# Relu mixtures of experts: the tiles of both batch halves in one TensorE pipeline

## What was changed

The two halves' 30 tiles go through one pipeline of 33 steps. All routing comes ahead of it. The unread products have three quarters of the columns and number 26, then 18 behind a wait for the first half's scattered rows, and 10 between the halves. The second bias, a FP32 row times a row of ones, becomes one product of K = 3: three bf16 rows that add up to the FP32 bias, made once at the start by GpSimd. Adding the first half's results and the next stage's norms move to late steps. GpSimd's two memsets for the scan stage stand one ahead of each gather.

```diff
-CONSTS, LATER = 16 * 10, 16 * 17
+CONSTS, LATER = 16 * 11, 16 * 17
 CP = 32
 SLOTS = 4
-KEEP = 44
+KEEP = (26, 18, 10)
+B2_STEPS = 9
...
+        b2p = sb("b2p", [P, E, D], BF16)
+        low_rows = sb("low_rows", [P, 1])
...
             if st["ready"]:
-                before = []
-                first = {n: [t(w, NTB - 1)] for n, w in enumerate(tasks_of(st))}
-                first.update({3 + n: [t(w, 1)] for n, w in enumerate(ROUTED)})
-                first[7] = [t("rweights", 0), t("rweights", 1)]
+                before = [t(w, NTB - 1) for w in tasks_of(st)] + [t(w, 1) for w in ROUTED]
             else:
                 before = [t(w, g) for g in range(NTB // B) for w in tasks_of(st)] + [t(w, 0) for w in ROUTED] + \
-                         [t(w, g) for g in range(NTB // B, NTB) for w in tasks_of(st)] + [t(ROUTED[0], 1)]
-                first = {n: [t(w, 1)] for n, w in enumerate(ROUTED[1:])}
-                first[5] = [t("rweights", 0), t("rweights", 1)]
-            second = {5 + i: [t("add", i)] for i in range(HT)}
+                         [t(w, g) for g in range(NTB // B, NTB) for w in tasks_of(st)] + [t(w, 1) for w in ROUTED]
+            along = {5: [t("rweights", 0), t("rweights", 1)]}
+            along.update({NTL + 11 + n: [t("add", 2 * n), t("add", 2 * n + 1)] for n in range(HT // 2)})
             if nxt:
-                second.update({5 + HT + n: [(nxt, w, g) for w in tasks_of(nxt)] for n, g in enumerate(range(NTB // B))})
-            return before, (first, second)
+                along.update({NTL + 11 + HT // 2 + n: [(nxt, w, g) for w in tasks_of(nxt)] for n, g in enumerate(range(NTB // B))})
+            return before, along
...
+            sp.dma_start(b2w[0:NPART], t_in["b2"].partition_broadcast(NPART)).then_inc(consts_in, 16)
...
-            e.wait_ge(relu_weights_in, 48 * (st["half"] // B + 1))
+            e.wait_ge(relu_weights_in, 32 * (st["half"] // B + 1))
+            e.wait_ge(pool_step, B2_STEPS)
             e.wait_ge(MX["y_read"], len(gelus) * NTB * E)
-            for b in range(B):
-                q = st["half"] + b
-                of = {}
-                at_least(e, RT["y_copied"], q * NTL)
-                for i in range(KEEP):
-                    e.matmul(ps[:, 4, :], identb[:], ones_b[:].unsqueeze(1).to_broadcast([P, 4, P]), start=True, stop=True)
-                for s in range(NTL + 3):
-                    n = q * NTL + s
-                    if s < NTL:
-                        g = [i0 <= s < i1 for i0, i1 in LOADS].index(True)
-                        if s == LOADS[g][0]:
-                            e.wait_ge(xt_in[b][g], 16 * (q // B + 1))
+            m, of = st["half"] // B, {}
+
+            def keep(n):
+                for i in range(n):
+                    e.matmul(ps[:, 5, P:4 * P], identb[:], ones_b[:].unsqueeze(1).to_broadcast([P, 3, P]), start=True, stop=True)
+
+            for s in range(B * NTL + 3):
+                n = st["half"] * NTL + s
+                if s < B * NTL:
+                    b, i = divmod(s, NTL)
+                    if i == 0:
                         at_least(e, RT["xT_ready"], n)
-                        e.transpose(ps[:, 5, 0:P], xt[:, b, s, :], ident[:]).then_inc(RT["t1_done"], 1)
-                    if 1 <= s <= NTL:
-                        n1 = n - 1
-                        if s == 1:
-                            e.wait_ge(RT["slots_ready"], q + 1)
-                        of[s - 1] = e.value_load(expert_of[0:1, b, s - 1:s], min_val=0, max_val=E - 1)
-                        e.wait_ge(RT["xT_ready"], n1 + 1)
-                        at_least(e, RT["h_copied"], n1 - 1)
-                        e.matmul(ps[:, n1 % 2, 0:F1], xsT[:, n1 % 2, :], up1[:, bass.ds(of[s - 1], 1), :].rearrange("p e f -> p (e f)"),
-                                 start=True, stop=True).then_inc(RT["up_done"], 1)
-                    if 2 <= s <= NTL + 1:
-                        n2 = n - 2
-                        e.wait_ge(RT["h_copied"], n2 + 1)
-                        at_least(e, RT["relu_done"], n2 - 1)
-                        for c in range(nf):
-                            mm = e.transpose(ps[:, 2 + n2 % 2, c * P:(c + 1) * P], hrow[:, n2 % 2, c * P:(c + 1) * P], ident[:])
-                        mm.then_inc(RT["t2_done"], 1)
-                    if s >= 3:
-                        n3, ex = n - 3, of[s - 3]
-                        e.wait_ge(RT["relu_done"], n3 + 1)
-                        at_least(e, RT["y_copied"], n3)
-                        to = ps[:, 4, 0:P]
-                        e.matmul(to, one_row[0:1], b2f[0:1, bass.ds(ex, 1), :].rearrange("p e d -> p (e d)"), start=True, stop=False)
-                        for c in range(nf):
-                            mm = e.matmul(to, hT[:, n3 % 2, c, :],
-                                          dn1[:, bass.ds(ex, 1), c, :].rearrange("p e d -> p (e d)"), start=False, stop=(c == nf - 1))
-                        mm.then_inc(RT["y_done"], 1)
-                    for task in along[b].get(s, []):
-                        task_tensor(e, *task)
+                        if b == 0:
+                            keep(KEEP[0])
+                            e.wait_ge(rows_moved[b], MOVE * (2 * m + 1))
+                        keep(KEEP[1 + b])
+                        e.wait_ge(RT["slots_ready"], st["half"] + b + 1)
+                    g = [i0 <= i < i1 for i0, i1 in LOADS].index(True)
+                    if i == LOADS[g][0]:
+                        e.wait_ge(xt_in[b][g], 16 * (m + 1))
+                    at_least(e, RT["xT_ready"], n)
+                    e.transpose(ps[:, 5, 0:P], xt[:, b, i, :], ident[:]).then_inc(RT["t1_done"], 1)
+                if 1 <= s <= B * NTL:
+                    n1 = n - 1
+                    b1, i1 = divmod(s - 1, NTL)
+                    of[s - 1] = e.value_load(expert_of[0:1, b1, i1:i1 + 1], min_val=0, max_val=E - 1)
+                    e.wait_ge(RT["xT_ready"], n1 + 1)
+                    at_least(e, RT["h_copied"], n1 - 1)
+                    e.matmul(ps[:, n1 % 2, 0:F1], xsT[:, n1 % 2, :], up1[:, bass.ds(of[s - 1], 1), :].rearrange("p e f -> p (e f)"),
+                             start=True, stop=True).then_inc(RT["up_done"], 1)
+                if 2 <= s <= B * NTL + 1:
+                    n2 = n - 2
+                    e.wait_ge(RT["h_copied"], n2 + 1)
+                    at_least(e, RT["relu_done"], n2 - 1)
+                    for c in range(nf):
+                        mm = e.transpose(ps[:, 2 + n2 % 2, c * P:(c + 1) * P], hrow[:, n2 % 2, c * P:(c + 1) * P], ident[:])
+                    mm.then_inc(RT["t2_done"], 1)
+                if s >= 3:
+                    n3, ex = n - 3, of[s - 3]
+                    e.wait_ge(RT["relu_done"], n3 + 1)
+                    at_least(e, RT["y_copied"], n3)
+                    to = ps[:, 4, 0:P]
+                    e.matmul(to, ones_b[0:NPART], b2p[0:NPART, bass.ds(ex, 1), :].rearrange("p e d -> p (e d)"), start=True, stop=False)
+                    for c in range(nf):
+                        mm = e.matmul(to, hT[:, n3 % 2, c, :],
+                                      dn1[:, bass.ds(ex, 1), c, :].rearrange("p e d -> p (e d)"), start=False, stop=(c == nf - 1))
+                    mm.then_inc(RT["y_done"], 1)
+                for task in along.get(s, []):
+                    task_tensor(e, *task)
...
-                if nxt and nxt["kind"] == "scan":
-                    e.wait_ge(MX["y_read"], len(gelus) * NTB * E)
-                    e.memset(czf, 0.0).then_inc(SC["zeroed"], 1)
-                    e.memset(aw, 0.0).then_inc(SC["zeroed"], 1)
                 for b in range(B):
+                    if nxt and nxt["kind"] == "scan":
+                        e.wait_ge(MX["y_read"], len(gelus) * NTB * E)
+                        e.memset((czf, aw)[b], 0.0).then_inc(SC["zeroed"], 1)
                     e.wait_ge(ys_in[b], 16 * len(STORES) * (m + 1))
                     for i in range(HT):
                         e.indirect_dma_start(yg[:, b, i, :], None, scratch[f"ys{b}"],
                                              bass.IndirectOffsetOnAxis(ap=slot_of[:, b, i:i + 1], axis=0)).then_inc(rows_moved[b], 16)
 
             pool_chain(e.memset(xn[:, TPB:TPB + HT, :], 0.0))
+            e.wait_ge(consts_in, CONSTS)
+            b2r, bias = b2p[0:NPART].rearrange("p e d -> p (e d)"), b2w[0:NPART]
+            pool_chain(e.tensor_tensor(low_rows[0:NPART], ident[0:NPART, 1:2], ident[0:NPART, 2:3], ALU.add))
+            for rows in (low_rows[0:NPART], ident[0:NPART, 2:3]):
+                pool_chain(e.tensor_copy(b2r, bias))
+                pool_chain(e.tensor_tensor(b2r, b2r, rows.to_broadcast([NPART, E * D]), ALU.mult))
+                pool_chain(e.tensor_tensor(bias, bias, b2r, ALU.subtract))
+            pool_chain(e.tensor_copy(b2r, bias))
+            assert pool_steps[0] == B2_STEPS
```

(41 more changed lines are left out.)

## The program it belongs to

```python
# LN(x) goes in; the caller adds 0.5 * result to x
B, S, D, E = (4, 256, 128, 8)
H = 2 * D
scores = jax.nn.softmax(x @ w_router + b_router, axis=2)
expert_probs = jnp.max(scores, axis=2)
expert_idx = jnp.argmax(scores, axis=2)
h = jax.nn.relu(jnp.einsum('bsd,edh->ebsh', x, w1) + b1[:, None, None, :])
y = jnp.einsum('ebsh,ehd->ebsd', h, w2) + b2[:, None, None, :]
onehot = jax.nn.one_hot(expert_idx, E, dtype=x.dtype)
out = jnp.einsum('ebsd,bse->bsd', y, onehot)
return out * expert_probs[..., None]
```

## Where the time went without the edit

| what | value |
|---|---|
| median of 3 timed executions | 1508.91 us (1505.88 to 1520.34) |
| the profiled execution's own time | 1495.84 us |
| its span | 1494.0 us |
| TensorE busy | 1192.3 us (80%) |
| first tile of the fourth stage, transpose begins | 879.12 us |
| last result copy of the fourth stage | 982.55 us, takes 0.30 us |
| first tile of the last stage | 1397.32 us |
| last result tile's product begins (L803) | 1473.54 us, takes 0.71 us |
| the first GpSimd weight remainder (L1535, 512 columns) | 14.61 us, takes 1.26 us |
| the first product of the first mixture (L702) | 24.68 us |

### One profiled run, no edit

How to read it: one execution, slowest core, us unless ns; L and a number is a source line. 1 busy time by engine, 2 the same in 40 slices (tenths; PEclk the granted TensorE clock), 3 DMA queues, 4 the chain that set the end, 5 groups by cost and what they waited for, 6 DMA issues and landing times.

```text
span 1494.0 us, 27113 instructions
## 1 busy us (share of the span) xinstructions
PE 1192.3 (80%) x9872; PEld 753.3 (50%) x9872; DVE 965.4 (65%) x2130; ACT 772.8 (52%) x1515; POOL 736.7 (49%) x650
## 2 busy tenths in 40 slices
PE   3889998378888888688999989926588888884994
PEld 2667676212222222366667757613466666663553
DVE  5897666587777775479766632346468878885322
ACT  4667766216565657665766612305655655541221
POOL 2766556463333321176656626225167878872222
PEclk9989999659898979788999985957579988876897
DMA  6200000111111120011000012111411111101122
GB/s 198 71 29 0 1 1 1 28 29 29 30 29 29 29 29 1 15 43 57 1 1 1 0 41 64 36 29 42 127 46 36 35 38 40 36 13 68 54 59 69
DMA packets 90600, 55.40 MB, mean 37 GB/s; under 512 B 54235, under 2 KB 83683, under 8 KB 89573
## 3 DMA queue, kind: packets, MB, share of 16 engines
q1 hardware_dynamic: 88421, 49.48, 12.5%
q0 software_dynamic: 2048, 4.20, 0.9%
HBM read 31.06 MB, written 14.20 MB: 30 GB/s over the span
## 4 chain that ended last, share of the span: by engine, by line
PE 47%; DVE 22%; ACT 12%; issue 11%; POOL 3%; DMA 2%; SPq 2%; POOLq 0%; DVEq 0%; ACTq 0%
PE ps L702 12%; PE ps L976 4%; PE ps L865 4%; PE ps L835 4%; PE ps L948 3%; DVE arena L1848 3%; PE ps L803 2%; DVE xn L1629 2%; ACT hr L1143 2%; DVE maxima L1851 2%; ACT arena L1244 2%; PE ps L961 2%; ACT arena L1143 2%; PE ps L787 2%; PE ps L771 2%
## 5 line engine op out<-in xcount | busy, mean ns | idle before, releaser
L1524 POOL TENSOR_TENSOR arena<-arena 128x512 f32<-128x512 f32 x126 | 214.6, 1722 | 91.8 <-ACT arena L1244 34.0
L702 PE MATMUL ps<-xp,wup 128*128 128x512 f32 x768 | 207.7, 416 | 13.0 <-ACT hr L1143 9.6
L1548 POOL TENSOR_TENSOR hr<-arena,hr 128x512 fp32r<-128x512 f32 x128 | 172.5, 1353 | 85.7 <-ACT hr L1143 85.6
L702 PE MATMUL ps<-hr,wdn 128*128 128x512 f32 x768 | 200.3, 411 | 2.5 <-issue 1.4
L1244 ACT ACTIVATE arena<-ps 128x512 f32<-128x512 f32 x256 | 144.0, 597 | 112.0 <-PE ps L948 105.8
L1143 ACT ACTIVATE arena<-ps 128x512 f32<-128x512 f32 x256 | 163.3, 638 | 61.9 <-PE ps L702 61.4
L1200 ACT ACTIVATE arena<-ps 128x1024 f32<-128x1024 f32 (+1 forms) x192 | 148.7, 810 | 85.8 <-PE ps L850 84.5
L1781 DVE TENSOR_TENSOR hr<-arena,hr 128x512 fp32r<-128x512 f32 x128 | 127.0, 1004 | 87.5 <-ACT hr L1143 86.3
L702 PEld LDWEIGHTS ps<-xp,wup 128*128 128x128 f32 x768 | 147.4, 199 | 62.4 <-POOL wup L1535 15.9
L1919 DVE TENSOR_TENSOR arena<-arena,ps 128x1024 f32<-128x1024 f32 x189 | 155.2, 858 | 26.8 <-PE ps L961 24.5
L1143 ACT ACTIVATE hr<-ps 128x512 fp32r<-128x512 f32 x256 | 165.5, 646 | 0.0
(11 more groups left out here) (236 smaller groups left out, 1957.8 us busy)
## 6 DMA issues: line engine op xcount, KB each, us to landing
arena<-up_dram SPq DMA_DIRECT2D x16, 256.0 KB, 2.9
arena<-dn_dram SPq DMA_DIRECT2D x16, 256.0 KB, 3.2
ys_rows<-arena SPq DMA_DIRECT2D x8, 320.0 KB, 2.5
arena<-up_dram SPq DMA_DIRECT2D x2, 1024.0 KB
arena<-dn_dram SPq DMA_DIRECT2D x2, 1024.0 KB
arena<-xs_rows SPq DMA_DIRECT2D x4, 512.0 KB, 4.6
b_parts<-arena SPq DMA_DIRECT2D x1, 1536.0 KB, 5.1
dt_parts<-arena SPq DMA_DIRECT2D x1, 1536.0 KB, 6.8
```

The lines of the kernel that those rows point to most:

```text
L702: mm = e.matmul(out, left(a), right(b), start=(first and n == 0), stop=(last and n == 2))
L1524: e.tensor_tensor(hsf[t % 3][:, cols], decayf[u % 2][:, t4 * W + cols.start:t4 * W + cols.stop], hsf[(t - 1) % 3][:, cols], ALU.mult).then ...
L1548: e.tensor_tensor(hr[:, ex % 2, 1, fc, :], hid[:, ex % 2, fc, :], hr[:, ex % 2, 0, fc, :], ALU.subtract).then_inc(MX["rest_pool"], 1)
```

## On the chip

The edit saved 2.5% of the run time.

The changed kernel takes 1471.98 us, the median of 5 executions (1457.12 to 1476.22), against 1507.83 us before (1504.65 to 1520.34). The ratio is 0.9747, with a 95% interval of 0.9703 to 0.9792: about 36 us faster. Ratios here leave disturbed executions out, so a ratio can differ from the quotient of two medians.

A forecast was written before the change was run, and what follows sets the result against it. Both Relu stages were taken as bound by TensorE and its clock; 36 us less in the fourth, 20 in the last, 1 back took 1508.9 to 1454, lifted to 1458 by a one-in-four clock fall; 8 in 10 between 1440 and 1487.

The forecast's parts named there:

- the largest one: Fourth stage, which ran from 879 to 983: forecast to end at 947, 36 us less, its first half keeping 2.4 GHz.
- Its first half now follows dense products without a gap and should keep 2.4 GHz.: Fourth stage's first half: 2.4 GHz instead of 1.2; one chance in four that the stage falls to 1.2 GHz.
- The gap between the halves: Between the halves: 44 unread products (10.71 us) become ten narrower ones (1.8 us), and a drain and fill, about 5 us, leave.
- 0.3 us less per step from the bias product: Each step: FP32 bias products (0.48 us) become one in bf16, 0.3 us less, giving 1.6 us high, 2.8 low.
- The routing ahead: Second half's routing before the first tile: about 1 us later in the last stage, 879.1 to about 883 in the fourth.
- A stall of 2 us for the adding of the first half: In each Relu stage, adding the first half's rows may stall VectorE for 2 us.
- 20 us were forecast for the last stage: Last stage, which ran from 1397 to 1475: 1398 plus 53 plus 4 is 1455, 20 us less.
- hides but for 1 us: Start: GpSimd's bias preparation, an estimated 13 us, hides behind the first mixture's routing but for 1 us.
- Ten narrow products between the halves cannot hold the clock: Both Relu stages: all 30 tiles run at the low level, 33 x 2.8 us; total about 1532 us.
- the strongest way to the other side: The case of ten thin products losing the clock: fourth stage ends 3 us later, last 19 later, about 1532 us.

## Afterwards

### Why the prediction was right, and where its steps were wrong

The forecast was 1458 us with a range of 1440 to 1487, and faster by over 1% at 0.9. Measured: 1471.98 us, in the range and faster, by 36 us where 50 were forecast against the median of before, 1507.83. Several terms were mis-sized, and the reason given for the largest one was incomplete.

- **The main cause.** The gain comes from TensorE's clock and from the gap between the halves. The largest single gain is the clock in the tiles of the fourth stage's first half: most steps took 3.37 us at a granted clock of 0.55 before, and the clock is 1.00 after; the 14 steps of this half took 46.32 us and now take 27.97 (the routing between them is gone, and ten unread products of 1.8 us are in). What keeps it is above all the bf16 bias product. With the FP32 product put back into the changed kernel, and no preparation at the start, the kernel took 1500.3 us (ratio 0.9878, which rests on two of four executions, 1482.37 and 1493.90); with the bf16 product over rows of zeros, which leaves the second bias out, and no preparation it took 1454.59 us (0.9651). That is 2.3%, some 34 us, for one product per tile. The bf16 bias alone, in the kernel before, brought 1.5% (1486.18 us), with the cost of its preparation in it; the merged pipeline alone 1.2%. Where TensorE fell to 1.2 GHz among tiles with the FP32 product it stayed there for the rest of the half in all traces but one place, busy for 29.00 of 29 us in one of them; in that place, with 59 unread products ahead in place of 44, it had fallen before the first bias product and was back at the second. The tiles with the bf16 product came back after four steps at most, wherever the fall did not come in the drain. The Trainium skill, page "TensorE: Matmul & The Clock Gate", Part 1, says that the default state is throttled and that activity releases the throttle. If activity is taken as the profile's busy time, the 29 us above do not fit it: busy all the time, at a granted clock of 0.50, TensorE was not released.
- **"Its first half now follows dense products without a gap and should keep 2.4 GHz."** It did keep it, but the reason does not carry it: with the FP32 product the same 44 products led into the same pipeline, and the clock fell in the first steps of both stages of the one execution that was profiled (1506.70 us). The bf16 product had been counted for its shorter time alone; that the same change also held a product that lets the clock come back was luck.
- **The gap between the halves: 44 unread products become ten thin ones, and a drain and fill of 5 us leave.** This term was right. From the last bias product of one half to the first of the next it took 17.28 us in the fourth stage and 17.10 in the last; it now takes 1.57 and 1.64, and the ten products lengthen an earlier step by 1.5. That is 14 us in each stage, as forecast (10.7 less 1.8, and 5).
- **0.3 us less per step from the bias product.** At 2.4 GHz the steps fell from 1.89 to 1.71 us, so 0.18, and not to 1.6; at 1.2 GHz from 3.37 to 2.86. The product itself got shorter by 0.26 us (0.48 to 0.22) and by 0.51 (0.79 to 0.28): at 1.2 GHz the step gained all of it, at 2.4 GHz only a part.
- **The routing ahead.** In the fourth stage the first tile came 23.3 us after the Gelu mixture's last sum (886.06 less 862.74) against 14.9 before, 8.4 later where 4 were counted; in the last stage it was 0.7 us earlier where 1 later was counted.
- **A stall of 2 us for the adding of the first half.** This was the wrong wait. While GpSimd gathers the first half's rows, VectorE, ScalarE and TensorE stop for 2.9 to 5.3 us, and the clock is low for about 8 us behind it. With the gathers moved behind the pipeline both were gone, and the stretch of products was 7 to 9 us shorter in each stage. In the kernel before, most of these gathers lay under the 44 unread products between the halves (gathers 938.40 to 948.12 us, products 934.61 to 945.32), where nobody waited for anything. The merging took that cover away: 20 us were forecast for the last stage and 9.5 came, 36 for the fourth and 24 came.
- **The GpSimd work at the start "hides but for 1 us".** It made the first product 8.3 us later. Its length was well guessed (12 us, 11.58 to 23.58), and TensorE did not wait for its end; VectorE did. Casts of 0.42 and 0.43 us took 2.34 and 1.79, and four normalisations took 5.41 in place of 1.49. With the work replaced by one memset, and so without the second bias, the first product began at 24.16 us instead of 32.96, and the kernel took 1454.59 us. The Trainium skill, page "SBUF — State Buffer", section "Who interferes with whom", says that VectorE's copies, casts and tensor_scalar in a 2-port mode and GpSimd's instructions exclude each other for a whole instruction. The trace agrees: the cast that began at 15.11 ended with 2.34 us only after GpSimd's instruction that began at 14.98 and took 2.18.
- **Ten narrow products between the halves cannot hold the clock** was the strongest way to the other side. They were 1.79 us and the clock was 1.00 behind them in both stages.
- **What the forecast had at nothing: the stages whose code is the same.** From the first product to GpSimd's last sum of the second Gelu mixture the trace has 839.49 us before and 829.78 after, with a granted clock of 0.86 and 0.95 from 380 to 600 us. The fourth stage's 24.4 us and the last one's 9.5, less 8.3 at the start, are 25.6 us; the measured 36 may hold some of this too. Its cause stays open.

### What to carry to other kernels

Where a stage runs at TensorE's low clock, look at what the tiles are made of before adding unread work around them: here, with one K = 1 FP32 product per tile, TensorE stayed at 1.2 GHz once it had fallen, in all places but one; with a bf16 product in its stead it came back within four steps. When two pipelines are merged, ask what lay under the gap that goes away: GpSimd's gathers did, and in the middle of the pipeline they cost 7 to 9 us each time. Small GpSimd work is not free because TensorE doesn't wait for it; look at which VectorE instructions run beside it.

### What the runs showed of the hardware beyond the forecast

- A GpSimd instruction over only 3 partitions delays a VectorE instruction over 128: 0.42 us became 2.34 us beside a 3 x 1024 instruction. Beside a 13.77 us memset, a VectorE instruction over 128 x 8 took 8.23 us in place of 0.17.
- During GpSimd's indirect DMAs VectorE and ScalarE stop together, with all they need in place. Timeline of VectorE and ScalarE in the last stage of the changed kernel (in brackets the idle time before, and what it is put down to):

```profile
1407.96 0.42 DVE L1826 COPY arena<-ps 128x256 f32<-128x256 f32 x1 [1.19 <-PE ps L793]
...
1413.66 0.29 DVE L1830 COPY arena<-ps 128x128 f32<-128x128 f32 x1 [5.28 <-remote]
1413.70 0.27 ACT L1172 COPY arena<-ps 128x128 f32<-128x128 f32 x1 [3.58 <-remote]
...
1415.12 0.42 DVE L1826 COPY arena<-ps 128x256 f32<-128x256 f32 x1 [1.17 <-remote]
```

  The first and the last of GpSimd's eight gathers there:

```profile
1403.66 0.97 POOL L1583 DMA_INDIRECT arena<-ys_rows,slot_of  x1 [33.05 <-DMA ys_rows<-arena]
...
1412.44 0.94 POOL L1583 DMA_INDIRECT arena<-ys_rows,slot_of  x1 [0.30 <-issue]
```

  The product that the copy at 1413.66 us (L1830) takes had ended at 1408.18 us, and the copy waits for nothing else in the program; the gathers ran from 1403.66 to 1413.38. The stop came in both stages of the four merged kernels that gather in mid-pipeline, and in neither stage of the one that gathers behind it. It is not tied to gathers alone, as the kernel with the bf16 bias alone stopped so during its scatters, while the kernel before did not during the same scatters. That the gathers bring it is shown by moving them; how they reach VectorE and ScalarE, and why not each time, stays open.
- What in the FP32 product keeps the clock low, its K of 1, its type or its two passes, stays open too: the runs changed all three at once.
